# A fused graph-attention and token-mixing kernel: joint drain, reordered first loop, graph-first opening with four bias products in strips

## The chip, the cores and the metric

The kernel runs on one core of a Trainium2 chip. The metric is the device time of one execution in microseconds (us). TensorE (PE) does the matrix products and transposes, with PEld its weight loads; VectorE (DVE) and ScalarE (ACT) work on vectors and empty PSUM; GpSimd (POOL) takes powers; SyncE (SP) issues most transfers. Each engine takes its instructions in the order in which the program was written for it, and semaphores tie the engines together.

## What is computed

Inputs are `x` of 128 x 64 x 384 and a 64 x 64 adjacency matrix per graph. Two blocks follow each other, each on the layer-normed rows and with a residual sum:

```
# block 1, per graph (N=64 nodes, D=384)
q, k   = x @ W1.T + b1, x @ W2.T + b2
att    = q @ k.T / 28
dia    = softmax(where(adj == 0, NEG, att));  prior = softmax(where(adj == 0, NEG, 6 * adj))
fusion = softmax(where(adj == 0, NEG, dia * prior))
g1     = fusion @ x @ W3.T + b3
g2     = softmax(where(adj == 1, NEG, att)) @ g1 @ W4.T + b4
x1     = x + g1 + g2
# block 2, per graph (12 heads, k = 10 of 64 rows routed)
normed = ln(ln(x1)) * g + b
scores = sigmoid(normed @ Wr + br);  routed = the k rows with the lowest scores
merged = where(routed, attention(normed) @ Wo + bo, (normed + scores * pooled) @ Wm + bm)
h      = ln(x1) + merged
out    = x1 + h + gelu(ln(h) @ W1 + bf1) @ W2 + bf2
```

## The kernel before

The 8192 rows are cut into G = 16 groups of 512 rows (T = 4 tiles of 128 rows, C = 3 chunks of 128 features). There are two long stages. The first does all but the MLP, and hands its rows to DRAM; the second does the MLP (1536 wide) group by group. Precise products are made of three fp32r products of high and low parts (`split`), so a `split` over 3 chunks is nine matmuls.

The first stage is software-pipelined. `over_groups` calls, on every engine, `opening()`, then `both(a, b, nxt, far)` once per step, then `drain(15, 14)`. In a step `a` is the group whose graph block ends, `b` the group (a - 1) in block 2, `nxt` the one whose graph block begins, `far` the one that is loaded. There are 14 steps with both an `a` and a `b`, 12 of them in a hardware loop; each takes some 57 us. What overlaps is set by hand alone: by the order in which each engine's `both` calls its helpers, and by the semaphores in them.

Names that the following speaks of, for PE:

- graph block: `xt` (L1413, transposes of normed rows), `queries_t` (27 matmuls with `wa`), `twice_mapped` (36 with `w43t`), `att` (L1438), `once_mapped` (9 per tile with `w3t`), `fn_t` (L1456, transposes of the attention tile FN), `nf` (L1469), `x1_rows` (L1481);
- block 2: `nht` (L1494), `mixed` (36 with `wmr`), `keys` (9 per chunk with `wk`), `spread` (L1514, scores to all rows), `gather` (L1521, picks rows, 4 products of 32 columns each), `gather_t` (L1535), `pooled_rows` (L1528), `picked_queries` (L1543), `attn_logits` (L1554), `prob_t` (L1561), `probable_rows` (L1577), `contexts`, `scatter_t`, `context_rows`, `scatter`;
- MLP: `turn` (L300), `up` (L312), `down` (L446).

DVE and ACT hold the counterparts: `att_logits` (from L993), `att_product` (from L1014), `att_blocks` (up to L1036, which completes FN), `x1_take`, `x1_stats`, `nh_rows` (L1073), `lows` (L973), `unrouted` (L1132), `queries` (L1143), `logits` (L1153), `probabilities` (L1160) on DVE; `fn_take` (L686), `nf_take` (L693), `xt_take` (L644, L645), `k_take` (L717), `sel_rows_take` (L722), `sel_take` (L726) and the exponentials on ACT. `km_high` and `km_low` split the key and mixing weights, `v_weights` scales the value weights, `w1_low` and `w2_low` (L323, L332) the low parts of the MLP's weights.

In `opening` PE first makes the combined weights out of W1 to W4, and then group 0's graph block, between products of weights with the bias b1: `by_feature` (L1738) makes a column vector by nine matmuls with one moving column each, `r_bias` a bias row by seven products with 128 rows of output. The graph block of group 0 has no block 2 beside it.

Of the kernel before, what the change touches and what calls it, by code (L numbers as in the profile page):

```python
# [26 lines left out]
P = 128  # L27
B, L, D = 128, 64, 384
C = D // P
# [45 lines left out]
def program(nc, x, adj, gW1, gb1, gW2, gb2, gW3, gb3, gW4, gb4, g1, b1, g2, b2, Wr, br, Wq, bq, Wk, bk,  # L75
# [12 lines left out]
    with ExitStack() as ctx:  # L88
# [72 lines left out]
        picked, biasrow = rowsel[:, 0:P], rowsel[:, P:2 * P]  # L161
        bo_row, bm_row = (flat(a)[0:1, C * D:C * D + D] for a in (hid, nh))
# [15 lines left out]
        with ExitStack() as stage:  # L178
            gnn_raw = {n: sb(f"raw_{n}", [P, C, D], F32, stage) for n in ("w1", "w2", "w3", "w4")}
            w4t = sb("w4t", [P, C, D], F32, stage)  # L180
            b2_bc, b3_bc = (sb(n, [P, C, P], F32, stage) for n in ("b2_bc", "b3_bc"))
            gnn_rows = sb("gnn_rows", [1, 2, D], F32, stage)
# [94 lines left out]
        W2_AHEAD, UP_AHEAD = 8, 2  # L277
# [37 lines left out]

        def w1_high(act, c):
# [17 lines left out]
        def mlp_sync(sp):  # L334
# [16 lines left out]

            sp.wait_ge(h_stored, 16 * G)
            mlp_groups(sp, group)
            store(G - 1)
            sp.wait_ge(mlp["stored"], 16 * G)
# [22 lines left out]
        def mlp_vector(dve):  # L378
            def split_hidden(g, m, first):
                dve.wait_ge(mlp["gelu_done"], g * FC + m + 1)  # L380

                if m >= R3:
                    dve.wait_ge(mlp["out_mm"], g * (FC - 1) + m - R3 + 1)
                elif not first and m < R3 - 1:
                    dve.wait_ge(mlp["out_mm"], g * (FC - 1) + m - R3 + 2)
                elif not first:
                    dve.wait_ge(mlp["out_tile"], g * T)
                nc.vector.tensor_copy(HID[0][:, m % R3, :], hid_f[:, m % R3, :]).then_inc(mlp["h_hi"], 1)  # L388
                dve.wait_ge(mlp["h_hi"], g * FC + m + 1)
                nc.vector.tensor_tensor(HID[1][:, m % R3, :], hid_f[:, m % R3, :], HID[0][:, m % R3, :], ALU.subtract)\  # L390
                    .then_inc(mlp["h_lo"], 1)

# [21 lines left out]
            def group(g, odd, first, last, second=False):  # L414
                for m in range(FC):
                    split_hidden(g, m, first)
# [18 lines left out]
        def mlp_tensor(pe):  # L435
            def down(g, k, first):

                pe.wait_ge(mlp["h_lo"], g * FC + k + 1)
                if first:
# [24 lines left out]
            pe.wait_ge(h_ready, G * T)  # L464
            mlp_groups(pe, group)

        with ExitStack() as c1:
# [13 lines left out]
                "gnn_small_loaded small_loaded w12_loaded w34_loaded kvm_loaded qo_loaded ones_set spread_made b1_spread wa_mm w3_mm "  # L481
                "w4_mm wa_hi w3_hi w43_hi w4t_taken wa_lo w3_lo w43_mm w43_lo u_step kvm_hi kvm_lo wv_ready c_mm kv_mm br_mm bq_mm wr_step b_step u_mm "
# [40 lines left out]
            with nc.Block() as block:  # L523
                gnn_small_loads = [(cst[:, :], consts[:, 0:CONST_W])]
                gnn_small_loads += [(col[n], column(v)) for n, v in (("gb1", gb1), ("gb2", gb2), ("gb3", gb3))]
                gnn_small_loads += [(gnn_rows[0:1, i, :], row(v)) for i, v in enumerate((gb3, gb4))]
                small_loads = [(col[n], column(v)) for n, v in
                               (("g1", g1), ("b1", b1), ("bq", bq), ("bk", bk), ("bv", bv), ("wr", Wr))]
                small_loads += [(rowsel, consts[:, CONST_W:CONST_W + 2 * P]), (br_one, br), (bo_row, row(bo)), (bm_row, row(bm))]
# [3 lines left out]
                def _(sp):  # L533
# [18 lines left out]
                    def opening():  # L552
# [3 lines left out]
                        chunked(gnn_raw["w1"], gW1, "w12_loaded")  # L556
                        chunked(gnn_raw["w2"], gW2, "w12_loaded")
# [80 lines left out]
                def _(act):  # L638
# [116 lines left out]
                    def both(a, b, nxt, far):  # L755
# [10 lines left out]
                        if b is not None:  # L766
                            wm_take(b, (3,))
                            z_exp(b)
                        if a is not None:
                            fn_take(a)  # L770
                        if b is not None:
                            k_take(b, (0,))
                        if a is not None:
                            nf_take(a)
                        if b is not None:
                            k_take(b, (1,))
# [34 lines left out]
                    def drain(a, b):  # L811
# [15 lines left out]
                        st_take(b, usual, True)  # L827
                        w1_high(act, 1)
                        nht_hi(a, final)
# [46 lines left out]
                    def opening():  # L876
# [968 lines left out]
```

## Time and profile before

| | us |
|---|---|
| median of 3 runs | 1850.43 (1847.78 to 1850.9) |
| profiled execution, its own time | 1849.65 |
| its span, first to last instruction | 1847.9 |
| opening, up to `queries_t` of group 1 | 102 |
| 14 steps with two groups in work | about 56.7 each |
| drain, up to the first `down` | from 913 to 1020.6 |
| MLP | from 1020.6 to 1843.3, then the last store |

The page gives busy time by engine. A timeline row is start, duration, engine, line, operation and, in brackets, how long the engine stood idle ahead of it and what ended the wait. The granted clock of TensorE is 1.00 at 2.4 GHz and 0.50 at 1.2 GHz.

### The profile page before, as it was taken

The numbers are of one execution on the slowest core, as the hardware profiler recorded it, in microseconds if no ns is written. First come the engines' busy times: TensorE is split into PE (matmuls) and PEld (weight loads), VectorE is DVE, ScalarE is ACT, GpSimd is POOL, SyncE is SP. The second block draws the span as 40 slices with busy tenths as digits, with TensorE's granted clock in tenths as the row PEclk, the third lists the DMA queues.
The fourth block names the chain that finished last, engine by engine and source line by source line (L and its number), as shares of the span: only waits on it lengthen the run. The fifth ranks groups of instructions, "written<-read, shape, count | busy, mean of one in ns | idle before, by whom it ended". The sixth has DMA issues, their size and how long they took to land.

```text
span 1847.9 us, 34345 instructions
## 1 busy us (share of the span) xinstructions
PE 1781.8 (96%) x13400; PEld 1516.0 (82%) x13400; DVE 1131.0 (61%) x2741; ACT 652.7 (35%) x1270; POOL 72.3 (4%) x69
## 2 busy tenths in 40 slices
PE   7799999999999999999977999999999999999999
PEld 5688777887877877778865899999998999999998
DVE  3478777787777787777765544445444544444543
ACT  2344444544545444445434222222222222222221
POOL 2000000000000000000000000000000000000000
PEclk8799999999999999999987999999999999999999
DMA  5011110111101111101221111111011111111010
GB/s 147 21 38 56 39 54 34 37 54 37 54 34 44 47 54 37 53 35 37 79 77 52 52 51 52 52 51 39 29 40 45 51 51 51 51 51 51 20 50 17
DMA packets 66679, 88.90 MB, mean 48 GB/s; under 512 B 11890, under 2 KB 66164, under 8 KB 66628
## 3 DMA queue, kind: packets, MB, share of 16 engines
q1 hardware_dynamic: 64768, 87.63, 14.0%
q0 software_dynamic: 512, 0.35, 0.2%
q8 instruction: 36, 0.59, 0.1%
q10 hardware_dynamic: 1348, 0.21, 0.1%
q14 instruction: 15, 0.12, 0.0%
HBM read 50.43 MB, written 37.75 MB: 48 GB/s over the span
## 4 chain that ended last, share of the span: by engine, by line
PE 94%; DVE 3%; ACT 1%; issue 1%; DMA 1%; ACTq 0%; DVEq 0%
PE bank L1386 27%; PE bank L312 22%; PE bank L446 22%; PE bank L1577 3%; PE bank L1481 2%; PE bank L1543 2%; PE bank L1606 2%; PE bank L1554 2%; PE bank L1438 1%; PE bank L1494 1%; PE bank L1588 1%; PE bank L1413 1%; PE bank L300 1%; PE bank L1614 1%; DVE FN L1036 1%; PE bank L1521 1%
## 5 line engine op out<-in xcount | busy, mean ns | idle before, releaser
L446 PE MATMUL bank<-w2s,hid 128*128 128x384 f32 x2304 | 438.9, 338 | 3.2 <-issue 3.2
L446 PEld LDWEIGHTS bank<-w2s,hid 128*128 128x128 f32 x2304 | 406.2, 189 | 17.1 <-issue 3.8
L371 ACT ACTIVATE kT<-bank,hb 128x512 f32<-128x512 f32 x192 | 132.1, 688 | 635.2 <-PE bank L312 635.2
L388 DVE CAST hid<-kT 128x512 fp32r<-128x512 f32 x192 | 82.0, 427 | 419.8 <-ACT kT L371 419.8
L312 PE MATMUL bank<-nht,w1s 128*128 128x512 f32 x864 | 217.0, 396 | 0.0
L312 PEld LDWEIGHTS bank<-nht,w1s 128*128 128x128 f32 x864 | 161.4, 189 | 30.6 <-issue 0.6
L312 PE MATMUL bank<-wk,w1s 128*128 128x512 f32 x576 | 149.5, 394 | 0.0
L390 DVE TENSOR_TENSOR hid<-kT,hid 128x512 fp32r<-128x512 f32 x192 | 133.0, 693 | 6.6
L312 PEld LDWEIGHTS bank<-wk,w1s 128*128 128x128 f32 x576 | 106.6, 187 | 17.5
L1386 PE MATMUL bank<-w3t,xt 128*128 128x384 f32 x576 | 116.8, 347 | 0.0
L1386 PE MATMUL bank<-w43t,xt 128*128 128x386 f32 x576 | 115.0, 350 | 0.0
L1386 PEld LDWEIGHTS bank<-w3t,xt 128*128 128x128 f32 x576 | 99.4, 189 | 16.9 <-issue 16.5
L1386 PE MATMUL bank<-nht,wk 128*128 128x512 f32 x432 | 112.7, 405 | 0.0
L1386 PE MATMUL bank<-wmr,nht 128*128 128x386 f32 x576 | 107.2, 344 | 5.3 <-DVE nht L973 5.3
L1386 PE MATMUL bank<-xt,wa 128*128 128x512 f32 x432 | 107.0, 399 | 2.1 <-DVE x L1045 1.4
L1386 PEld LDWEIGHTS bank<-wmr,nht 128*128 128x128 f32 x576 | 103.8, 192 | 5.8 <-DVE nht L973 5.5
L1386 PEld LDWEIGHTS bank<-w43t,xt 128*128 128x128 f32 x576 | 101.4, 191 | 3.3
L1386 PEld LDWEIGHTS bank<-xt,wa 128*128 128x128 f32 x432 | 78.9, 188 | 19.6 <-DVE x L1045 2.1
L1386 PEld LDWEIGHTS bank<-nht,wk 128*128 128x128 f32 x432 | 77.6, 188 | 17.4 <-issue 0.6
L312 PE MATMUL bank<-wmr,w1s 128*128 128x512 f32 x288 | 82.8, 396 | 0.0
L652 ACT ACTIVATE v_sb<-bank,cols 128x512 f32<-128x512 f32 x48 | 33.0, 688 | 98.6 <-PE bank L1386 98.6
L312 PEld LDWEIGHTS bank<-wmr,w1s 128*128 128x128 f32 x288 | 54.0, 187 | 13.1
(278 smaller groups left out, 2380.4 us busy)
## 6 DMA issues: line engine op xcount, KB each, us to landing
x_in<-in_x SPq DMA_DIRECT2D x16, 768.0 KB, 4.6
x_scratch<-x SPq DMA_DIRECT2D x16, 768.0 KB, 3.6
hid<-h_scratch SPq DMA_DIRECT2D x16, 768.0 KB, 4.5
x<-x_scratch SPq DMA_DIRECT2D x16, 768.0 KB, 6.1
out<-y_sb SPq DMA_DIRECT2D x16, 768.0 KB, 3.6
h_scratch<-y_sb SPq DMA_DIRECT2D x15, 768.0 KB, 3.6
raw_w<-in_L_gnn_W SPq DMA_DIRECT2D x4, 576.0 KB, 9.8
w_raw<-in_L_ffn_W SPq DMA_DIRECT2D x3, 768.0 KB, 8.9
```

What stands on the lines that cost most here:

```text
L312: mm = nc.tensor.matmul(bank[4 + m % 2][:, :], W1S[a][:, c, m * P:(m + 1) * P], NT2B[odd][b][c], start=(c == 0 and i == 0), stop=(c == C - ...
L371: nc.scalar.activation(hid_f[:, m % R3, :], bank[4 + m % 2][:, :], ACT.Gelu, bias=hb[:, m:m + 1]).then_inc(mlp["gelu_done"], 1)
L388: nc.vector.tensor_copy(HID[0][:, m % R3, :], hid_f[:, m % R3, :]).then_inc(mlp["h_hi"], 1)
L390: nc.vector.tensor_tensor(HID[1][:, m % R3, :], hid_f[:, m % R3, :], HID[0][:, m % R3, :], ALU.subtract)\
L446: mm = nc.tensor.matmul(bank[t][:, 0:D], HID[a][:, k % R3, ts], W2S[b][:, k, :], start=(k == 0 and i == 0), stop=(k == FC - 1 and i == 2))
L652: nc.scalar.activation(t_f[:, m, :], bank[T_BANK[m]][:, :], ACT.Identity, bias=cT[:, m:m + 1]).then_inc(q["t_taken"], 1)
L1386: mm = nc.tensor.matmul(out, lhs[a][c], rhs[b][c], start=(c == 0 and i == 0), stop=(c == C - 1 and i == 2))
L1481: mm = nc.tensor.matmul(bank[X1_BANK[t]][parts(i), 0:D], TNF[:, t, i * L:(i + 1) * L], SV[:, t, i, :], start=True, stop=True)
L1543: mm = nc.tensor.matmul(w.bank[Q_BANK][:, m * GB * K:(m + 1) * GB * K], WQ[:, c, tile(m)], selT[:, c, :, 0:PICKS], start=(c == 0), stop=(c ...
L1554: mm = nc.tensor.matmul(w.bank[LG_BANK][f * S:f * S + HQ * K, b * L:(b + 1) * L], q_blk[:, b, of:of + HQ * K], w.kT[:, at:at + L], start=( ...
L1577: mm = nc.tensor.matmul(w.bank[U_BANK[2 * c + i]][:, t * H * K:(t + 1) * H * K], w.nh[r, t, tile(c)], pT[r, t, :, 0:HQ * K], start=True, s ...
L1606: mm = nc.tensor.matmul(w.bank[POOL_BANK][t * S:t * S + PICKS, 0:D], ctxT[:, c, t * PICKS:(t + 1) * PICKS], WO[:, c, :], start=False, stop ...
```

## The change

Eight things are changed; nothing of the sum that is computed is left out.

1. Opening, loads: W1 and W2 of the graph block come in 6 transfers of one chunk instead of 2, and PE's first product goes chunk by chunk (chunk loop outside).
2. Opening, row pairs: two products with one row each become one product with two rows (`gnn_rows`; `bo` and `bm` as `om_rows` with the selectors `om_at`).
3. Opening, strips: b1 with Wk, Wv, Wq and Wm, which were three `by_feature` (nine one-column products each) and three 128-row products, become 12 products of 32 columns into four strips of one bank; ACT copies the bank to `sel_rows`, three transposes give the columns, and one product with `b1_at` the row.
4. Opening, order: PE does group 0's `queries_t`, `twice_mapped`, `att` and all of `once_mapped` ahead of the bias products; DVE does `att_logits`, `att_product` and `att_blocks` of group 0 ahead of the low parts of the mixing weights; group 1's start is written out.
5. Loop, PE: `keys` chunk 0 and `spread` go ahead of `fn_t`; `nf` goes behind `keys` chunk 1; `pooled_rows` and `gather_t` go ahead of `x1_rows`; `scatter_t` goes behind `once_mapped` tile 0. ACT takes `k_take` in the matching order.
6. Drain, DVE: `both_scales` and `nh_rows` of group 15 ahead of `queries` of 14, its `lows` ahead of `logits`, `unrouted` ahead of `queries` of 15, and fewer `w2_low` in between (`W2_AHEAD` 6 for 8). ACT does `nht_hi` ahead of `w1_high(1)`.
7. MLP's start: `split_hidden` of the first hidden tile goes ahead of the last `merge`; PE waits for that merge only at its first `down`.
8. End: the last group's output goes out in 4 stores of one tile (192 KB), each as soon as it is there, for one of 768 KB.

The core of the diff, in this order: the last store and the first loads (SP), ACT's opening, the strips (PE's opening), and DVE's drain:

```diff
-            store(G - 1)
-            sp.wait_ge(mlp["stored"], 16 * G)
+            store_last(G - 1)
+            sp.wait_ge(mlp["stored"], 16 * (G - 1 + T))
...
-                        chunked(gnn_raw["w1"], gW1, "w12_loaded")
-                        chunked(gnn_raw["w2"], gW2, "w12_loaded")
+                        for c in range(C):
+                            for n, src in (("w1", gW1), ("w2", gW2)):
+                                sp.dma_start(gnn_raw[n][:, c, :], chunks(src)[:, c, :]).then_inc(q[f"w12_loaded{c}"], 16)
...
+                        exp_prior(0)
+                        v3_take(0, (0, 1))
+                        exp_att(0)
+                        v3_take(0, (2, 3))
+                        act.wait_ge(q["vec_mm"], 1)
+                        nc.scalar.copy(sel_rows[:, :], bank[6][:, 0:D]).then_inc(q["vec_taken"], 1)
+                        km_high(1)
+                        exp_product(0)
                         v_weights()
-                        v3_take(0, (0, 1))
-                        km_high(1)
-                        exp_prior(0)
-                        exp_att(0)
+                        fn_take(0)
...
+                        for c in range(C):
+                            for i, w in enumerate((raw["wk"], raw["wv"], WQ, raw["wm"])):
+                                mm = nc.tensor.matmul(bank[6][strip(i), 0:D], b1_bc[:, c, 0:S], w[:, c, :], start=(c == 0), stop=(c == C - 1))
+                        mm.then_inc(q["vec_mm"], 1)
...
                         x1_stats(a)
-                        queries(b)
                         both_scales(a)
                         nh_rows(a, final)
+                        queries(b)
+                        lows(NHT_BANK, NHT, "nht_hi", "nht_lo", a, range(C), final)
                         logits(b)
                         w1_low(dve, 0)
                         probabilities(b)
-                        lows(NHT_BANK, NHT, "nht_hi", "nht_lo", a, range(C), final)
```

Three places show the order. First PE in the opening of before, from group 0's first transposes to `fn_t`; `cols,hid`, `cols,nh` and `cols,wq` are the three `by_feature`:

```order
L1413 MATMUL bank<-cst,xn 128x128 x12
L1738 MATMUL bank<-cols,hid 128x1 x9
L1386 MATMUL bank<-xt,wa 128x512 x27
...
L1738 MATMUL bank<-cols,nh 128x1 x9
L1386 MATMUL bank<-w43t,xt 128x386 x36
L1796 MATMUL bank<-y_sb,kT 128x384 x3
...
L1738 MATMUL bank<-cols,wq 128x1 x9
L1438 MATMUL bank<-xt_f,v_sb 64x64 x24
L1805 MATMUL bank<-wo,kT 128x384 x3
L1386 MATMUL bank<-w3t,xt 128x384 x36
L1456 MATMUL bank<-cst,FN 128x128 x4
```

and PE in the opening of the changed kernel; L1827 are the strips, of which four of twelve are shown:

```order
L1447 MATMUL bank<-cst,xn 128x128 x12
L1420 MATMUL bank<-xt,wa 128x512 x27
L1420 MATMUL bank<-w43t,xt 128x386 x36
L1472 MATMUL bank<-xt_f,v_sb 64x64 x24
L1420 MATMUL bank<-w3t,xt 128x384 x36
L1827 MATMUL bank<-hid,kT 32x384
L1827 MATMUL bank<-nh,kT 32x384
L1827 MATMUL bank<-wq,kT 32x384
L1827 MATMUL bank<-y_sb,kT 32x384
...
L1834 MATMUL bank<-cst,sel_rows 128x128 x3
L1836 MATMUL bank<-sel_rows,kT 128x384
L1490 MATMUL bank<-cst,FN 128x128 x4
```

`att` (xt_f,v_sb) now follows the two big products at once, and what depends on b1 stands between `once_mapped` and `fn_t`.

Second, PE in a step of the loop, before, from the last of `mixed` to `picked_queries`:

```order
L1386 MATMUL bank<-wmr,nht 128x386 x36
L1456 MATMUL bank<-cst,FN 128x128 x4
L1386 MATMUL bank<-nht,wk 128x512 x9
L1514 MATMUL bank<-cmp,cst 128x256
L1469 MATMUL bank<-TNF,FN 64x64 x8
...
L1521 MATMUL bank<-nh,scat 32x384 x4
L1481 MATMUL bank<-SV,TNF 64x384 x8
L1535 MATMUL bank<-cst,sel_rows 128x128 x3
L1528 MATMUL bank<-y_sb,pool_w 32x384 x4
L1543 MATMUL bank<-selT,wq 128x80 x9
```

and the same stretch of the changed kernel:

```order
L1420 MATMUL bank<-wmr,nht 128x386 x36
L1420 MATMUL bank<-nht,wk 128x512 x9
L1548 MATMUL bank<-cmp,cst 128x256
L1490 MATMUL bank<-cst,FN 128x128 x4
...
L1555 MATMUL bank<-nh,scat 32x384 x4
L1562 MATMUL bank<-y_sb,pool_w 32x384 x4
L1569 MATMUL bank<-cst,sel_rows 128x128 x3
L1515 MATMUL bank<-SV,TNF 64x384 x8
L1577 MATMUL bank<-selT,wq 128x80 x9
```

`fn_t` stands 10 matmuls later, and between `gather` and `gather_t` stands `pooled_rows` where `x1_rows` stood.

Third, DVE in the drain, before, from the last statistic of group 15:

```order
L1060 TENSOR_SCALAR small<-small 128x4
L1143 TENSOR_TENSOR q_blk<-bank,cols 32x8x3x10 x4
L1065 TENSOR_TENSOR small<-small 128x4
L1073 TENSOR_SCALAR SV<-x,mvh,small 128x384 x4
L1153 TENSOR_REDUCE small<-bank 128x8
L1154 TENSOR_TENSOR kT<-bank,small 128x512
L323 TENSOR_TENSOR w1s<-w_raw,w1s 128x1536
L1160 TENSOR_REDUCE small<-kT 128x8
L1161 RECIPROCAL small<-small 128x8
L1162 TENSOR_TENSOR kT<-kT,small 128x512
L973 TENSOR_TENSOR nht<-bank,nht 128x512 x3
```

and in the changed kernel:

```order
L1082 TENSOR_SCALAR small<-small 128x4
L1087 TENSOR_TENSOR small<-small 128x4
L1095 TENSOR_SCALAR SV<-x,mvh,small 128x384 x4
L1165 TENSOR_TENSOR q_blk<-bank,cols 32x8x3x10 x4
L995 TENSOR_TENSOR nht<-bank,nht 128x512 x3
L1175 TENSOR_REDUCE small<-bank 128x8
L1176 TENSOR_TENSOR kT<-bank,small 128x512
```

The rows of group 15 (SV) and the low parts of their transposes (nht) stand ahead of group 14's logits.

## Rows read from the trace of the kernel before

**Rows 1.** The page: PE's busy time, and its granted clock in 40 slices of the span.

```profile
PE 1781.8 (96%) x13400; PEld 1516.0 (82%) x13400; DVE 1131.0 (61%) x2741; ACT 652.7 (35%) x1270; POOL 72.3 (4%) x69
PEclk8799999999999999999987999999999999999999
```

**Rows 2.** PE's waits: waiting line, releaser, us in total, times, longest.

```profile
PE bank L1456 <- DVE FN L1036: 26.6, 16, 13.8
...
PE bank L1386 <- DVE nht L973: 5.3, 1, 5.3
PE bank L1561 <- DVE SV L1162: 5.3, 1, 5.3
PE bank L446 <- issue: 3.2, 1, 3.2
```

**Rows 3.** Timeline of PE, opening.

```profile
7.61 8.41 PE L1752 MATMUL bank<-raw_w 128*128 128x384 f32 x18 [7.61 <-DMA raw_w<-in_L_gnn_W]
17.25 2.21 PE L1738 MATMUL bank<-cols,raw_w 128*128 128x1 f32 x18 [1.23 <-DVE b_bc L1272]
...
21.27 3.84 PE L1738 MATMUL bank<-cols,raw_w 128*128 128x1 f32 x18
...
39.34 0.80 PE L1777 MATMUL bank<-gnn_rows,kT 1*128 1x384 f32 x2
...
44.14 6.43 PE L1386 MATMUL bank<-xt,wa 128*128 128x512 f32 x27 [0.63 <-ACT xt_f L645]
...
53.48 8.06 PE L1386 MATMUL bank<-w43t,xt 128*128 128x386 f32 x36
...
92.34 1.11 PE L1456 MATMUL bank<-cst,FN 128*128 128x128 f32 x4 [13.85 <-DVE FN L1036]
...
102.08 6.46 PE L1386 MATMUL bank<-xt,wa 128*128 128x512 f32 x27 [1.43 <-DVE x L1045]
108.37 6.52 PE L1386 MATMUL bank<-w43t,xt 128*128 128x386 f32 x36
114.83 1.62 PE L1438 MATMUL bank<-xt_f,v_sb 128*64 128x64 f32 x48
```

**Rows 4.** Busy time by stretch: length, PE, PEld, DVE, ACT, POOL, PE's granted clock, DMA share, GB/s.

```profile
19.30:32.50 13.20, 12.85 (x49) 11.00 (x50) 4.96 (x15) 2.49 (x6) 1.04 (x1) 0.50 0.44 159
...
53.00:56.60 3.60, 3.60 (x15) 3.60 (x16) 3.42 (x16) 0.00 (x0) 1.01 (x1) 0.54 0.02 5
```

**Rows 5.** Timeline of DVE, opening: the attention of group 0.

```profile
82.13 0.42 DVE L993 TENSOR_TENSOR att_sb<-bank,small 128x256 f32<-128x256 f32 x1
...
91.44 0.85 DVE L1036 TENSOR_TENSOR FN<-prior,small 64x256 f32<-64x256 f32 x2
```

**Rows 6.** Timeline of PE, one step of the loop.

```profile
528.28 0.66 PE L1456 MATMUL bank<-cst,FN 128*128 128x128 f32 x4 [0.85 <-DVE FN L1036]
...
535.43 2.35 PE L1386 MATMUL bank<-nht,wk 128*128 128x512 f32 x9
537.71 0.85 PE L1521 MATMUL bank<-nh,scat 128*32 128x384 f32 x8
```

**Rows 7.** Timeline of ACT, the same step.

```profile
534.99 0.58 ACT L644 CAST xt<-bank 128x512 fp32r<-128x512 f32 x1
...
538.67 0.54 ACT L722 COPY sel_rows<-bank 128x384 f32<-128x384 f32 x1
```

**Rows 8.** Timeline of DVE, drain.

```profile
942.42 1.66 DVE L1143 TENSOR_TENSOR q_blk<-bank,cols 32x240 f32<-32x240 f32 x4 [3.46 <-PE bank L1543]
...
944.30 1.65 DVE L1073 TENSOR_SCALAR SV<-x,mvh,small 128x384 f32<-128x384 f32 x4
...
956.08 1.88 DVE L973 TENSOR_TENSOR nht<-bank,nht 128x512 fp32r<-128x512 f32 x3
```

**Rows 9.** Timeline of SP: the last store.

```profile
1843.88 0.38 SPq L350 DMA_DIRECT2D out<-y_sb  x1
```

**Rows 10.** Transfers of the loop, 150 to 900: count, size, us from issue to landing.

```profile
adj_in<-in_adj SPq DMA_DIRECT2D x13, 128.0 KB, 3.9
```

More of the change, by code:

```diff
@@ L415, in group @@
                 for m in range(FC):
-                    split_hidden(g, m, first)
+                    if not first or m > 0:
+                        split_hidden(dve, g, m, first)
                     if first and W2_AHEAD + m < FC:
@@ L438, in down @@
                 pe.wait_ge(mlp["h_lo"], g * FC + k + 1)
+                if first and k == 0:
+                    pe.wait_ge(h_ready, G * T)
                 if first:
@@ L1360, in opening @@
                         x_stats(1)
-                        key_and_value_bias()
                         km_low(0)
+                        att_logits(0)
+                        x_rows(1)
+                        att_product(0)
+                        att_blocks(0)
                         km_low(1)
                         router_column()
+                        key_and_value_bias()
+                        query_weights()
+                        xt_lo(1)
+                        x1_take(0, range(T))
+                        x1_stats_open(0, 0)
+                        x1_stats_open(0, 1)
+                        x1_stats(0)
                         dve.wait_ge(q["rb_mm"], 1)
                         nc.vector.tensor_copy(r_bias[:, :], bank[4][:, 0:D]).then_inc(q["b_step"], 1)
-                        query_weights()
-                        x_rows(1)
-                        att_logits(0)
-                        both(0, None, 1, 2)
+                        x_and_bias(1)
+                        masks(1)
+                        xt_lo_wrap(1)
+                        x_stats(2)
+                        both_scales(0)
+                        nh_rows(0)
+                        att_logits(1)
+                        hid_rows(0)
+                        x_rows(2)
                     over_groups(dve, opening, both, drain)
@@ L1625, in both @@
                             mixed(b, range(T))
+                        if b is not None:
+                            keys(b, (0,))
+                            spread(b)
                         if a is not None:
@@ L1628, in both @@
                         if b is not None:
-                            keys(b, (0,), late=lambda: nf_inputs(a))
-                            spread(b)
+                            keys(b, (1,), late=lambda: nf_inputs(a))
                         elif a is not None:
@@ L1641, in both @@
                             gather(b)
+                            pooled_rows(b)
+                            gather_t(b)
                         if a is not None:
@@ L1780, in opening @@
                         xt(0, first=True)
+                        pe.wait_ge(q["u_step"], 3)
+                        queries_t(0, range(C))
+                        twice_mapped(0, range(T))
+                        att(0)
+                        once_mapped(0, range(T))
                         pe.wait_ge(q["kvm_loaded"], 48)
@@ L1806, in opening @@
                         mm.then_inc(q["rb_mm"], 1)
-                        once_mapped(0, (0, 1))
-                        both(0, None, 1, 2)
+                        queries_t(1, range(C))
+                        twice_mapped(1, range(T))
+                        att(1)
+                        once_mapped(1, (0, 1))
                         pe.wait_ge(q["kvm_lo"], 2 * C)
```

131 lines of the change are left out of this document (67 added, 64 removed).

## The prediction

> **What bounds the kernel now.** I read the page first: PE is busy 96% of the span, and its granted clock is below full in three places only, the first tenth of the span and around the middle [rows 1]. The MLP and the loop are thus a stream of matmuls that no edit here shortens; what can go is idle time and half-speed time of PE. The list of waits says where PE idles [rows 2]: 26.6 us ahead of `fn_t` (L1456) in 16 waits, of which one of 13.85 lies in the opening and fifteen of (26.6 - 13.85) / 15 = 0.85 in the steps and the drain; then single waits of the drain, 5.3, 5.3 and 3.2. Timelines of the opening, one step and the drain tell who is late [rows 3, 5 to 8]. The profiled execution took 1849.65 us, 1.75 outside its span of 1847.9, and is 0.8 under the median of 1850.43. I sum against 1849.65.
>
> **Opening, loads by chunk: a small loss.** PE's first product starts at 7.61, once W1 and W2 are there, and ends at 16.02; then PE waits until 17.25 for DVE's spread of the small bias vectors [rows 3]. That wait stays where it is, so an earlier first product ends earlier and buys nothing. It costs something: PE then stands idle for some 6 us instead of 1.2. In the trace the granted clock was 0.50 from 19.3 to 32.5 [rows 4], after that idle time and one-column products. The nine one-column products at 17.25 took 2.21 us, the same at half clock 3.84 [rows 3]. If the clock is low already at 17.25, I lose 3.84 - 2.21 = 1.6; bounds 0 and 3. I take 1.6. The two-row product saves one of 0.80 [rows 3].
>
> **Opening, order.** Group 0's `queries_t` started at 44.14 [rows 3]; now at 44.14 + 1.6 - 0.8 = 44.9 (the `by_feature` that stood ahead of it hid a wait for ACT's copies, which decide). At full clock it takes 6.4, `twice_mapped` 6.5 and `att` 1.6, as for group 1 [rows 3], so `att` ends at 59.4. Before, DVE began `att_logits` only at 82.13, since the low parts of both weight matrices stood ahead, and had FN ready 10.2 us later, at 92.29 [rows 5]. Two paths lead to FN now. By DVE: 59.4 + 10.2, and up to 1 for `x_rows` of group 1 in between, is 70.6. By ACT, whose queue has `exp_product` behind the copy of the strips and `km_high(1)`: PE does the four tiles of `once_mapped` (36 matmuls, 6.5, as at 108.37 [rows 3]) until 65.9 and the strips until 68.4; the copy and three scalings of about 0.54 each, as L722 [rows 7], end at 70.6; the exponential and `att_blocks` (its last pair 0.85 [rows 5]) take about 2, an estimate. So `fn_t` starts near 72.6 instead of 92.34: 19.7 earlier. What is behind `fn_t` up to group 1's `queries_t` took 102.08 - 92.34 = 9.7 [rows 3], set by ACT's copies and DVE's `x1_take`; the `bv_rows` product (once 2.5 us on PE's path) now lies beside that. From 102.08 on, the order is as before. The strips and all products with b1 stand under the wait for FN, whose remaining idle I put at 1 us. If that cover were gone, they would cost about 5 us.
>
> Strips: four products of 32 columns in strips of one bank are what `gather` does, 0.85 us for four [rows 6]; three rounds take 2.5. Were they to run one after the other at some 0.7 each, 12 would take 8.4, a case below. The Trainium skill, "TensorEngine Tiling (Array Packing)", section Tiling Modes, says that changing the tiling mode drains TensorE. The trace has such a change at `gather`: `keys` ahead of it starts 2.28 us before it at 535.43 and its busy time is 2.35 [rows 6], so no drain of more than 0.1 us is seen there; by the rule as by the row, two changes here would cost some 0.2.
>
> A last correction is the clock. `twice_mapped` at 53.48 took 8.06 where group 1's took 6.52; no idle time stood ahead of it, and its first part ran at a granted clock of 0.54 [rows 3, 4]: one-column products ahead of it were enough. Such a fall may still come, at the start of `queries_t` (idle some 2 us ahead, where a `by_feature` stood) or behind `fn_t`; each costs up to 1.6. I take 1.2 off: the opening gives **18.5**, between 14 (three falls) and 20.5 (none, and no loss at the loads).
>
> **Loop.** `fn_t` waited 0.85 in each step. Now `keys` chunk 0 (2.35 long [rows 6]) and `spread` stand ahead, longer than the wait, so the wait goes. What is late next is ACT. `gather_t` needs ACT's copy `sel_rows`, which stands behind the six copies of `xt_take`: they begin at 534.99, and the copy runs from 538.67 to 539.21 [rows 7]. PE's `gather` began at 537.71 [rows 6]; `x1_rows` hid the copy. Now only `pooled_rows` does, with the same shapes as `gather` (0.79 from start to start each): `gather_t` could start at 537.71 + 1.58 = 539.29, and the copy is there at 539.21 or, with the semaphore and `nf_take` directly ahead of `xt_take`, up to 0.15 later. I take 0.1 lost per step: 14 x (0.85 - 0.1) = **10.5**. Bounds: 14 x 0.85 = 11.9, and nothing, or 1 lost, if the copy comes 0.9 late. `spread` goes up by 0.4 and needs DVE's `score_diag`; it is behind FN by 0.9, and FN was ready at 528.2, so it is there about when `spread` starts (529.4). On DVE, `x1_take` waits longer, but `queries` behind it waits for PE anyway. `scatter_t` behind `once_mapped` tile 0 delays ACT's copies by some 0.2, where PE has work.
>
> **Drain.** Group 15's `nh_rows` stood behind `queries` (1.66) on DVE and began at 944.30; POOL's power was done before `queries` began at 942.42 [rows 8], so it moves up by 1.9. Its `lows` at 956.08 stood behind `logits`, a `w1_low` and `probabilities` [rows 8], and that is PE's wait of 5.3 for `nht` [rows 2]; now they follow ACT's copies, and are done while PE runs `attn_logits` of group 14. 1.9 + 5.3 = 7.2. The wait of 5.3 for SV (L1561) was DVE's `unrouted` and `merge` standing ahead of group 15's `logits`; one goes up under PE's `picked_queries`, and a `w2_low` pair leaves the chain: 1.3 more. The wait of 3.2 ahead of the first `down` [rows 2] was `merge` and then `split_hidden` (1.1); the split moves ahead: 1.0. Sum **9.5**, between 6 (the clock, already low there, eats a third) and 12 (SV's wait gone further). The six `w2_low` left until the MLP meet one `down` each of over 2 us.
>
> **Last store.** It is issued at 1843.88, and the span ends at 1847.9 [rows 9]: 4.0 for 768 KB. Now only a quarter is left at that point. If all 4.0 were data, 3.0 would go; a transfer of 128 KB lands in 3.9 [rows 10], and by that nothing goes. I take **1.5**. The Trainium skill, "DMA: Bandwidth & Descriptors", section Bandwidth, asks for at least 1 MiB per transfer and measures 32% efficiency at 64 KB; no row here shows a 192 KB store, and by that rule the four would run less efficiently and could give back the 1.5, within the range.
>
> **Sum.** 18.5 + 10.5 + 9.5 + 1.5 = 40.0; 1849.65 - 40.0 = 1809.7.
>
> **Rivals.** (A) *The loop's wait moves and does not go.* `gather_t` waits for ACT in each step, if ACT's copy is 0.5 to 0.9 later than I have it. For it: 0.08 us of slack in my count [rows 6, 7]. Against it: the semaphores' order leaves ACT no added work in the step. Loss up to 11: 1820.
> (B) *The strips do not overlap, or the chain over ACT is longer.* ACT's copy waits for all 12, with `exp_product` behind it in its queue, so 8.4 - 2.5 = 6 us would go into the chain to FN: 1816. Against it: `gather`'s 0.85 [rows 6].
> (C) *Slower: the clock falls in each step.* `gather`, `pooled_rows`, `gather_t`, `x1_rows` and `picked_queries` now stand in a row, all small. If PE's granted clock went to 1.2 GHz there, work that takes 3.3 us at full clock would take 6.6, and 14 such delays of 3.3 are 46: 1810 + 46 = 1856. It decides from 40 / 14 = 2.9 us per step on. Where it did happen, behind one-column products, it cost 8.06 - 6.52 = 1.5 [rows 3]. Against it: the clock is full through all steps of before [rows 1], with nearly the same small products.
> (D) *No effect*, as if FN's lateness just moved: would need the opening to give nothing though DVE's 82.13 has no data reason. 1849.
>
> **How the numbers follow.** Forecast 0.72, A 0.12, B 0.10, C 0.03, D 0.03. The likeliest time is 1810. The range takes the forecast's bounds, 1849.65 less 47 (20.5, 11.9, 12 and 3) and less 30 (14, 9.5, 6 and 0), and reaches up over B and A: 1802 to 1823. What a measurement of this kernel can tell from no change is about 0.2%, 3.7 us. Faster 0.94 (forecast, A, B), same 0.03 (D), slower 0.03 (C).
>
> **What would show it.** After: `fn_t`'s wait in the steps gone from the list, and `gather_t` (L1569) in it with at most 2 us in all; group 0's `fn_t` near 73 and group 1's `queries_t` near 83; PE idle from 11 to 17 and a low clock from there; the strips at 2.5 us; the three single waits of the drain [rows 2] down from 13.8 to about 6; the last store's landing about 2.5 us behind its issue. Wrong, if a new wait in each step stands under A's or C's name, or if `queries_t` of group 1 is later than 88.

## The result, and the profile after

The median of four runs is 1796.93 us (1794.84 to 1798.21), against 1849.49 (1847.78 to 1850.9) for four runs of the kernel before: a ratio of 0.9715, 95% interval 0.9698 to 0.9732. That is 52.6 us saved where I forecast 40, and 5 us below the low end of my range. The profiled span fell from 1847.9 to 1794.1, by 53.8. The same landmarks on PE in both traces split it:

| stretch | before | after | saved | forecast |
|---|---|---|---|---|
| start to `queries_t` of group 1 | 102.08 | 80.05 | 22.0 | 18.5 |
| from there to `once_mapped`, third tile, in the drain (913.06, 876.26) | 810.98 | 796.21 | 14.8 | 10.5 |
| from there to the first `down` | 107.51 | 94.64 | 12.9 | 9.5 |
| the first `down` and the `up` behind it | 6.79 | 4.24 | 2.55 | 0 |
| rest of the MLP, to the last product's start | 811.41 | 811.41 | 0 | 0 |
| from the last `down` to the end of the span | 9.13 | 7.55 | 1.6 | 1.5 |

The page of the changed kernel, PE's busy time and the granted clock in 40 slices:

```profile
PE 1762.3 (98%) x13365; PEld 1500.9 (84%) x13365; DVE 1134.9 (63%) x2739; ACT 653.8 (36%) x1271; POOL 72.4 (4%) x71
PEclk8999999999999999999998999999999999999999
```

PE's waits after, as in [rows 2]:

```profile
...
PE bank L1595 <- DVE SV L1184: 3.9, 1, 3.9
...
PE bank L455 <- issue: 2.1, 1, 2.1
PE bank L1490 <- DVE FN L1058: 1.8, 2, 1.0
...
PE bank L1595 <- DVE kT L1184: 1.4, 1, 1.4
```

The wait for FN went from 26.6 us in 16 waits to 1.8 in two (L1490 was L1456): one is left in the opening and one in the drain, none in the loop. `gather_t` (L1569) does not appear; it does wait, but too briefly for the list (below). PE was busy for 19.5 us less than before (1781.8 to 1762.3). Some 6 of these are work that the change took away: the products with b1 and those with single rows, as far as items 2 and 3 of the change touch them, took 11.5 us in the opening of before and take 5.2 now. The other 13 are neither a wait nor work taken away, but the same products, faster at the full clock or overlapped more (busy time counts two products that overlap only once). My sum had no such term.

The opening of the changed kernel on PE, as in [rows 3]:

```profile
4.99 4.21 PE L1786 MATMUL bank<-raw_w 128*128 128x384 f32 x6 [4.99 <-DMA raw_w<-in_L_gnn_W]
9.41 5.01 PE L1786 MATMUL bank<-raw_w 128*128 128x384 f32 x12 [0.21 <-DMA raw_w<-in_L_gnn_W]
15.25 2.14 PE L1772 MATMUL bank<-cols,raw_w 128*128 128x1 f32 x18 [0.83 <-DVE b_bc L1292]
18.54 2.18 PE L1779 MATMUL bank<-cst,raw_w 128*128 128x128 f32 x9 [1.15 <-DMA raw_w<-in_L_gnn_W]
...
42.72 6.43 PE L1420 MATMUL bank<-xt,wa 128*128 128x512 f32 x27 [2.56 <-ACT xt_f L656]
...
63.42 0.51 PE L1827 MATMUL bank<-hid,kT 128*32 128x384 f32 x1
63.42 0.51 PE L1827 MATMUL bank<-nh,kT 128*32 128x384 f32 x1
...
69.54 1.11 PE L1490 MATMUL bank<-cst,FN 128*128 128x128 f32 x4 [0.95 <-DVE FN L1058]
...
72.38 2.82 PE L1447 MATMUL bank<-cst,xn 128*128 128x128 f32 x12
...
80.05 2.30 PE L1420 MATMUL bank<-xt,wa 128*128 128x512 f32 x8
```

Group 0's `queries_t` starts 1.4 us earlier than before; I had it 0.8 later. The strips' first four products start within 0.02 us of each other; two of them are shown. `fn_t` stands at 69.54 (forecast 72.6), and `queries_t` of group 1 at 80.05 (forecast 83.6). Behind `fn_t`'s wait of 0.95 the twelve products on `xn` took 2.82, where with that wait gone they take 1.53 (below). That is half clock, and the rows by stretch say so:

```profile
70.00:76.00 6.00, 5.33 (x36) 4.07 (x36) 4.52 (x19) 3.79 (x9) 0.00 (x0) 0.50 0.01 3
76.00:78.00 2.00, 2.00 (x16) 0.77 (x12) 1.71 (x4) 0.81 (x3) 0.00 (x0) 0.99 0.00 0
```

(The columns are those of [rows 4]; the granted clock is third from the end.)

In the loop the step that took 56.67 us takes 55.60. PE at `fn_t`, changed kernel:

```profile
547.18 6.53 PE L1420 MATMUL bank<-wmr,nht 128*128 128x386 f32 x36
553.55 2.25 PE L1420 MATMUL bank<-nht,wk 128*128 128x512 f32 x9
555.64 0.61 PE L1548 MATMUL bank<-cmp,cst 128*128 128x256 f32 x2
556.09 0.60 PE L1490 MATMUL bank<-cst,FN 128*128 128x128 f32 x4
```

Before, the same 36 products of `mixed` started at 520.90, and `fn_t` 7.38 later [rows 6]: 6.53 of work and 0.85 idle. Now the next product starts 6.37 behind `mixed`'s start. The wait cost 7.38 - 6.37 = 1.01 and not 0.85: a product that waits can't start while the one ahead of it ends, and that overlap (0.16) was lost too.

`gather_t` still waits for ACT's copy, 0.12 us in each step. In the step before, `pooled_rows` ends at 507.96 + 0.83 = 508.79, the copy at 508.33 + 0.53 = 508.86, and `gather_t` starts at 508.91. First PE, then ACT:

```profile
507.96 0.83 PE L1562 MATMUL bank<-y_sb,pool_w 128*32 128x384 f32 x8
508.91 0.55 PE L1569 MATMUL bank<-cst,sel_rows 128*128 128x128 f32 x3
```

```profile
508.33 0.53 ACT L733 COPY sel_rows<-bank 128x384 f32<-128x384 f32 x1
```

The drain on PE, group 14's end and the first `down`:

```profile
903.38 2.21 PE L1577 MATMUL bank<-selT,wq 128*128 128x80 f32 x18 [0.80 <-ACT selT L737]
905.43 1.61 PE L1528 MATMUL bank<-cst,SV 128*128 128x128 f32 x12
907.48 1.99 PE L1588 MATMUL bank<-kT,q_blk 128*30 128x64 f32 x96 [0.45 <-DVE q_blk L1165]
909.40 3.46 PE L1420 MATMUL bank<-wmr,nht 128*128 128x386 f32 x18
914.21 0.66 PE L1595 MATMUL bank<-cst,kT 128*128 128x128 f32 x4 [1.36 <-DVE kT L1184]
...
970.90 2.32 PE L455 MATMUL bank<-w2s,hid 128*128 128x384 f32 x12 [2.14 <-issue]
973.05 2.25 PE L313 MATMUL bank<-nht,w1s 128*128 128x512 f32 x9
```

### The profile page after: what moved, and what is told of

Same layout as the page of the kernel before. It is cut to its first block, busy times and chain, and to the rows that moved or that the text cites. A ratio compares the mean times of both kernels' runs of the same rounds, so it can differ in the third digit from the quotient of the medians.

```text
span 1794.1 us, 34282 instructions
## 1 busy us (share of the span) xinstructions
PE 1762.3 (98%) x13365; PEld 1500.9 (84%) x13365; DVE 1134.9 (63%) x2739; ACT 653.8 (36%) x1271; POOL 72.4 (4%) x71
## 4 chain that ended last, share of the span: by engine, by line
PE 92%; ACT 5%; DVE 1%; issue 1%; DMA 1%; SPq 0%; POOL 0%; ACTq 0%; DVEq 0%
PE bank L1420 27%; PE bank L313 22%; PE bank L455 22%; PE bank L1611 3%; PE bank L1515 2%; PE bank L1640 2%; PE bank L1577 2%; PE bank L1588 2%; PE bank L1472 1%; ACT xt_f L656 1%; PE bank L1622 1%; PE bank L301 1%; ACT xt L655 1%; PE bank L1528 1%; ACT kT L728 1%
## 5 line engine op out<-in xcount | busy, mean ns | idle before, releaser
L313 PEld LDWEIGHTS bank<-wk,w1s 128*128 128x128 f32 x576 | 106.6, 187 | 17.5
```

Source lines behind the costliest of these rows:

```text
L313: mm = nc.tensor.matmul(bank[4 + m % 2][:, :], W1S[a][:, c, m * P:(m + 1) * P], NT2B[odd][b][c], start=(c == 0 and i == 0), stop=(c == C - ...
```

## Experiments

**The loop, all of it or `fn_t` alone.** Both are the kernel before with one part of the change. The first has the whole new order of the loop on PE and ACT, the second only this, with ACT's `k_take` in the matching order:

```diff
+keys(b, (0,))
+spread(b)
 fn_t(a)
-keys(b, (0,), late=lambda: nf_inputs(a))
-spread(b)
-nf(a)
-keys(b, (1,))
+keys(b, (1,), late=lambda: nf_inputs(a))
+nf(a)
```

> The kernel before with the change's reorder of the loop alone (PE's and ACT's steps); opening, drain and last store as before. Theory 1 (a wait costs more than its idle time, since the matmul behind it no longer overlaps the one ahead: 7.38 us from mixed to fn_t before, 6.37 from mixed to keys after, 1.01 for a wait of 0.85): 14 steps give about 14.8, so 1849.5 - 14.8 = 1834.7. Rival (each wait was worth its 0.85, and the rest of what the steps gained came with the changed opening or drain): 11.9, 1837.6.

> The kernel before with fn_t and nf moved one keys chunk back (and ACT's k_take with them), but gather, x1_rows and scatter_t where they were. Theory 1: nearly all of the loop's gain is the vanished wait, one step lasts 1.0 less (55.66 for 56.67), 14 steps give 14. Rival (moving pooled_rows and gather_t ahead of x1_rows and scatter_t back has a gain of its own of 0.2 per step): 11.9 here.

The whole loop order gave 1834.38 us, ratio 0.992 (0.9901 to 0.9938), and a loop of 900.24 - 104.28 = 795.96 us instead of 810.98: 15.0 for 14 steps, 1.07 per step. `fn_t` alone: 1837.01, and 900.91 - 105.31 = 795.60. So the loop's gain is the move of `fn_t`, all of it; the new places of `gather_t`, `pooled_rows` and `scatter_t` are worth nothing that shows. With `fn_t` alone PE has no idle time left in these 795.60 us; with the whole order it stands idle for 1.5 of 795.96, as it waits ahead of `gather_t`, and its busy time is 1.2 shorter by overlap. The expected 14 to 15 us came (15.0 and 15.4), and the rivals' 11.9 did not. The rows with `fn_t` alone read as those of the changed kernel, 6.36 from `mixed` to `keys`:

```profile
516.43 6.53 PE L1385 MATMUL bank<-wmr,nht 128*128 128x386 f32 x36
522.79 2.25 PE L1385 MATMUL bank<-nht,wk 128*128 128x512 f32 x9
```

**The drain's moves undone, one by one and together.** The changed kernel, with group 15's nh rows behind `queries` again, or its low products behind `probabilities` again:

```diff
-both_scales(a)
-nh_rows(a, final)
 queries(b)
+both_scales(a)
+nh_rows(a, final)
 lows(NHT_BANK, NHT, "nht_hi", "nht_lo", a, range(C), final)
```

```diff
-lows(NHT_BANK, NHT, "nht_hi", "nht_lo", a, range(C), final)
 logits(b)
 w1_low(dve, 0)
 probabilities(b)
+lows(NHT_BANK, NHT, "nht_hi", "nht_lo", a, range(C), final)
```

> The changed kernel with queries ahead of both_scales and nh_rows in DVE's drain again; lows stays ahead of logits. Measured from picked_queries of group 14 to prob_t of group 14 on PE (21.9 us before, 10.8 changed). Theory 2 (the drain's extra gain is the granted clock, which fell to 0.50 in the wait of 2.5 us for nh_rows and stayed low over nht, attn_logits and mixed): 1.9 of delay and 5 for the clock, about 17.5. Rival (the clock follows the long wait for nht alone, which stays gone here): 1.9 later only, 12.7, at full clock.

> The changed kernel with lows of group 15 behind logits and probabilities in DVE's drain again; nh_rows stays ahead of queries. The same stretch of PE. Theory 2: nht and attn_logits at full clock (1.6 and 2.0 us), mixed starts 5.4 late and its 18 matmuls take 5.4 for 3.5 at half clock; prob_t's wait of 1.4 goes: about 16.8. Rival (the clock had fallen for the small products themselves): nht and attn_logits at half clock here too, 3.3 each.

> The changed kernel with both moves of the drain undone (queries(b) ahead of the nh rows, and the low products behind the probabilities), logits(a) and the early split kept. Theory (a wait costs its idle time and, where the clock falls behind it, the second half of what follows at 0.5): picked_queries to prob_t about 20 to 22 us as in before (21.91) against 10.83 in after; the first down and up at half clock again (4.18 and 2.98 in before); in all 10 to 12 us, span 1804 to 1806. Rival (only the idle time counts, 2.46 + 5.35 - 1.8 = 6.0, and the clock is as in after by chance of the run): span about 1800.

| | median or single time | `picked_queries` to `prob_t` | idle in it |
|---|---|---|---|
| before | 1849.49 | 21.91 | 2.46 + 5.35 |
| both undone | 1808.03 | 20.82 | 2.46 + 5.35 |
| lows late | 1802.75 | 16.66 | 0.45 + 5.35 |
| nh rows late | 1800.79 | 15.06 | 2.46 + 1.36 |
| after | 1796.93 | 10.83 | 0.45 + 1.36 |

PE with both undone:

```profile
909.00 3.35 PE L1528 MATMUL bank<-cst,SV 128*128 128x128 f32 x12 [2.46 <-DVE SV L1095]
912.28 2.61 PE L1588 MATMUL bank<-kT,q_blk 128*30 128x64 f32 x96
920.24 5.08 PE L1420 MATMUL bank<-wmr,nht 128*128 128x386 f32 x18 [5.35 <-DVE nht L995]
...
981.26 3.64 PE L455 MATMUL bank<-w2s,hid 128*128 128x384 f32 x12 [2.14 <-issue]
```

And its granted clock there:

```profile
908.00:912.00 4.00, 3.00 (x12) 0.50 0.01 4
...
920.00:924.00 4.00, 3.76 (x12) 0.51 0.01 2
```

(Span slice, PE busy with its count, granted clock, DMA share, GB/s.) Both moves bring 9.99 us, of which the idle time accounts for 7.81 - 1.81 = 6.0. The other 4.0 is the same work, longer behind each wait, where the granted clock was 0.50 or on its way back: 3.35 instead of 1.61, 2.61 instead of 1.99, 5.08 instead of 3.46. "Nothing but the idle time counts" would have given a span of about 1800; it was 1806.0. The two moves do not lean on each other: alone they cost 4.2 and 5.8, and 4.2 + 5.8 = 10.0. With the nh rows late the clock was back in time for `mixed` (3.46), so the stretch took 15.06, between the expected 17.5 and its rival's 12.7; with the lows late `nht` and `attn_logits` ran at full clock and `mixed` took 5.41, which gives the expected 16.8 nearly (16.66). Each of these three is one execution. The first `down` is another matter. It took 3.64 here, 3.02 with only the lows late, 2.34 with only the nh rows late, and 2.32 in the changed kernel; behind the old wait of 3.20 it took 4.18 in before and with `fn_t` moved alone, but 2.32 with the whole loop order, whose drain is the old one. With the drain unchanged and the strips in another order (below) it took 3.55. So its speed varies among executions without a cause in the drain that shows, and the 2.55 us of that stretch are in part chance.

**Loads by chunk undone.** PE's first product has its old order again too.

```diff
-for c in range(C):
-    for n, src in (("w1", gW1), ("w2", gW2)):
-        sp.dma_start(gnn_raw[n][:, c, :], chunks(src)[:, c, :]).then_inc(q[f"w12_loaded{c}"], 16)
+chunked(gnn_raw["w1"], gW1, "w12_loaded0")
+chunked(gnn_raw["w2"], gW2, "w12_loaded0")
```

> The changed kernel with its first weight loads as whole tensors again: gW1 and gW2 by one transfer each, and the first 27 products wait for both. Chunk theory (what the record of after suggests): the first product starts near 14.3 us, where it stood at 14.40 in before, and not at 4.99; the 27 products then end near 23.5 instead of 14.4, of which some is hidden, since the transposes of w3 waited 1.15 us for a transfer at 18.5 in after. The first queries_t moves from 42.72 to about 46.5 to 48, and the span grows by 4 to 5 us, to about 1798.5. My forecast's theory: chunks cost 1.6 us, so the span falls to about 1792.5. Between them: no change, 1794, if the loads of w3 and w4 bind either way.

1796.34 us, span 1794.4: no difference, the third of the cases expected. Neither my forecast's loss of 1.6 nor the gain of 4 to 5 came. PE with whole loads:

```profile
7.57 7.98 PE L1785 MATMUL bank<-raw_w 128*128 128x384 f32 x18 [7.57 <-DMA raw_w<-in_L_gnn_W]
...
18.19 2.14 PE L1778 MATMUL bank<-cst,raw_w 128*128 128x128 f32 x9 [0.24 <-DMA raw_w<-in_L_gnn_W]
...
42.61 7.88 PE L1419 MATMUL bank<-xt,wa 128*128 128x512 f32 x27 [2.53 <-ACT xt_f L655]
```

The first product starts 2.6 later, and the products end about 1 us later (15.5 against 14.4), not at 23.5 as the chunk theory said, which had taken 14.40 for their start in before, where they start at 7.61 [rows 3]. Either way PE then waits for w3 and w4, which land near 18. The record to watch was that transfer, in both traces.

**Strips in another order.** The same products, by strip and not by chunk:

```diff
-for c in range(C):
-    for i, w in enumerate((raw["wk"], raw["wv"], WQ, raw["wm"])):
+for i, w in enumerate((raw["wk"], raw["wv"], WQ, raw["wm"])):
+    for c in range(C):
```

> The changed kernel with the order of the twelve strip products turned round: product outermost, chunk inside, so that three products of one strip follow each other before the next strip begins. The same work. Theory of overlap (strips side by side run together when neighbours in the queue differ in strip): the twelve took 2.1 us in after, four abreast; in this order only the neighbours at the change of strip can meet, so they take 4 to 8 us and the span grows by 2 to 6 us, to 1796 to 1800. Rival B of the prediction (they never overlapped, and the shorter rows alone made them cheap): nothing changes, 1794.

1801.54 us, span 1799.6. In the changed kernel the strips take 65.49 - 63.42 = 2.07; here:

```profile
65.59 1.16 PE L1827 MATMUL bank<-hid,kT 128*32 128x384 f32 x3
66.27 0.51 PE L1827 MATMUL bank<-nh,kT 128*32 128x384 f32 x1
...
68.61 1.13 PE L1827 MATMUL bank<-y_sb,kT 128*32 128x384 f32 x3
69.67 0.83 PE L1830 MATMUL bank<-cols,kT 128*128 128x1 f32 x6
```

69.67 - 65.59 = 4.08, 2.0 more. The overlap is real, and its loss in part costs 2 us in this place. Of the other 3.5 us, 2.2 lie ahead of the strips (65.59 against 63.42; `queries_t` of group 0 took 8.02 for 6.43 at a low clock) and 1.2 in the first `down`, 3.55 for 2.32: both vary among executions of the same code. Even in this order strips overlap where one meets the next: the first row of `hid` ends at 66.75, and `nh` starts at 66.27. In the changed kernel the first records of a strip start 0.35 apart (63.42 and 63.77), so 24 of them one by one would take some 8 us, an estimate, and the overlap is worth 6 in all. Rival B is excluded: the overlap is what makes the strips cheap.

**GpSimd's memsets behind the spread.** DVE's six small products took 4.01 us after, 1.27 before, one of them 3.17.

```diff
+pool.wait_ge(q["spread_made"], 1)
 nc.gpsimd.memset(scat[:, :, :], 0.0)
```

> The changed kernel with GpSimd's three memsets behind VectorE's spread of the gnn rows. Theory (VectorE and GpSimd exclude each other at SBUF): the six products of ones and a column take about 1.27 us as in before, not 4.01, and TensorE's spread at 15.25 loses its wait of 0.83; the time is unchanged or up to 0.8 us shorter, since the transposes behind it wait for a transfer anyway (18.54, 1.15). Rival (VectorE's long instruction waits for something else, the landing of a row or instruction loading): it still takes about 4 us.

On DVE, 1.45 us instead of 4.01. First the changed kernel, then this one, then the run with both drain moves undone, where the memsets have their old place and DVE starts at the same moment:

```profile
11.09 4.01 DVE L1292 TENSOR_SCALAR b_bc<-kT,cols 128x128 f32<-128x128 f32 x6 [9.58 <-DMA gnn_rows<-in_L_gnn_b]
```

```profile
9.71 1.45 DVE L1293 TENSOR_SCALAR b_bc<-kT,cols 128x128 f32<-128x128 f32 x6 [8.20 <-DMA gnn_rows<-in_L_gnn_b]
```

```profile
9.70 4.56 DVE L1292 TENSOR_SCALAR b_bc<-kT,cols 128x128 f32<-128x128 f32 x6 [8.19 <-DMA gnn_rows<-in_L_gnn_b]
```

So the memsets' place matters: at the same start, 4.56 us with them in front and 1.45 without. In the seven executions of the changed opening where the spread was long, it was one product that took 3.2 to 3.5 us and ended within 0.2 us of the memsets, whose last ends at 12.45 + 1.72 = 14.17 in the changed kernel. That the two engines exclude each other is not shown by this. The profile has the memsets start at 12.17 in all of these runs, this one included, and the long product begin at 10.8 to 11.2; starts on GpSimd are rough in it. In two executions with the memsets in their old place, where the spread began at 9.07 and 9.21, it took only 1.92 and 1.73. The move gave no time (1798.6), since PE then waited 3.50 instead of 1.15 for w3. The 1.7 above the median came with a clock that rose 2 us later; one execution can't tell it from that. The Trainium skill, "SBUF — State Buffer", section Who interferes with whom, says that VectorE in a 2-port mode and GpSimd share a pair of ports as an exclusive lock, and the one that comes second waits for the whole instruction. The 4.56 against 1.45 fits that; the recorded starts don't show who came second.

**One last store.**

```diff
-store_last(G - 1)
-sp.wait_ge(mlp["stored"], 16 * (G - 1 + T))
+store(G - 1)
+sp.wait_ge(mlp["stored"], 16 * G)
```

> The changed kernel with the last group's output stored by one transfer again. Theory: the stretch from the last down product's start to the end goes back from 7.55 us to about 9.1 (9.13 in before), span about 1.5 us longer than after's where the opening's clock is alike; the single 768 KB transfer lands about 3.6 us after its issue against 2.0 for each quarter. Rival (the four issues in a row bind as much as the bytes): the stretch stays within 0.4 us of 7.55.

1797.24, span 1795.2, and from the last `down` to the end 1795.2 - 1786.15 = 9.05 us against 7.55: 1.5, as expected. The span differs by less, 1.1, since this execution's opening was 0.35 shorter (79.70). After, the transfers of the output (count, size, us from issue to landing):

```profile
out<-y_sb SPq DMA_DIRECT2D x15, 768.0 KB, 3.6
out<-y_sb SPq DMA_DIRECT2D x4, 192.0 KB, 2.0
```

**More of the same.** If a wait costs more than its idle time, the ones that are left should pay too. Three moves in the changed kernel: on ACT `exp_product(0)` goes ahead of `km_high(1)`; `up(0, 2)` goes ahead of the first `down`; in the drain `keys(b, 0)` and `spread` go ahead of `fn_t`, with ACT's `k_take`. The first two were also run alone, the third was not.

```diff
+exp_product(0)
 km_high(1)
-exp_product(0)
```

> The changed kernel with exp_product(0) ahead of km_high(1) on ScalarE in the opening. Theory: fn_t of group 0 waited 0.95 for FN, whose chain goes over that exponential; its idle goes, and 0.2 of overlap with it, and if the half-clock stretch behind it (70 to 76 us in after) gets shorter, up to 1.3 more; queries_t of group 1 between 77.5 and 79.2 instead of 80.05, median 1794.5 to 1796. Rival (v_weights and km_high(1) are then late for bv_rows and the matrices of group 1): queries_t of group 1 waits, 1797 or more.

```diff
-W2_AHEAD, UP_AHEAD = 6, 2
+W2_AHEAD, UP_AHEAD = 6, 3
 scatter(a, final)
+up(pe, 0, 0, 2, True)
```

> The changed kernel with up(0, 2) ahead of the first down alone; up products take no part of that wait. Theory: the wait of 2.1 ahead of the first down (for the nh rows' last landing and the split hidden part, put down to issue) is filled by 2.3 us of products that would come later anyway, so the drain gives 2.1, and the median is near 1794.8; that the first down may run at a higher clock is worth at most 0.2 more, since it took 2.32 in after. Rival (the wait is on something that comes later because the products do): 1796.9, no change.

```diff
+keys(b, (0,))
+spread(b)
 fn_t(a)
-spread(b)
-keys(b, (0,))
```

> The changed kernel with three more moves of the same sort: in the drain keys(b, 0) and the spread stand ahead of fn_t as in the loop (their waits were 0.85 and 0.41), up(0, 2) stands before the first down, whose wait was 2.1, and exp_product(0) stands ahead of km_high(1) on ScalarE in the opening. Theory (a short wait on TensorE costs its idle time and some lost overlap, 1.0 for 0.85): drain 1.4 to 1.6 less, first down 1.5 to 2.1 less, opening 0 to 0.9 less, in all 3 to 4.5 us: about 1793 us, ratio to before about 0.9695. Rival (the waits move on: what VectorE and ScalarE deliver late, is late for the next product as well): less than 1 us gained, 1796 to 1798.

The exponential first: 1792.81 (four runs, ratio 0.9694, 0.967 to 0.9718), span 1791.1, where 1794.5 to 1796 was expected. The opening on PE:

```profile
68.79 0.65 PE L1490 MATMUL bank<-cst,FN 128*128 128x128 f32 x4
70.24 0.68 PE L1503 MATMUL bank<-TNF,FN 64*64 64x64 f32 x16 [0.80 <-ACT TNF L697]
70.86 1.53 PE L1447 MATMUL bank<-cst,xn 128*128 128x128 f32 x12
...
77.48 4.70 PE L1420 MATMUL bank<-xt,wa 128*128 128x512 f32 x19
```

The idle time of 0.95 ahead of `fn_t` is gone, and so is the half clock: 0.65 instead of 1.11, 1.53 instead of 2.82. Its stretch:

```profile
70.00:76.00 6.00, 5.62 (x45) 3.01 (x46) 4.94 (x20) 4.20 (x10) 0.00 (x0) 1.00 0.01 3
```

0.50 in the changed kernel, 1.00 here. `queries_t` of group 1 is 2.57 earlier, for 0.95 of idle time. It happened again in the kernel with all three moves (77.53). The twelve products on `xn` took 1.53 in both, and 2.44 to 2.82 in all nine executions that kept the wait of 0.92 to 0.96, so this is no chance of one execution. The `up` alone: 1793.27 (four runs, 0.9696, 0.9672 to 0.972; expected 1794.8), span 1792.3; from the loop to the last `down` it saves 2.1, the wait and no more, as expected, since that `down` was at full clock already. All three: 1793 was expected, and it is **1790.93** (five runs, 1788.2 to 1792.86; ratio 0.9688, 0.9671 to 0.9705), the fastest of all here. Its drain shows the third move: from the third tile of `once_mapped` to `picked_queries` of group 14 it takes 25.48 us instead of 27.12, 1.6 less, as expected. The three intervals overlap, and so do they with the changed kernel's (0.9698 to 0.9732), and the medians come from different chips. So their order isn't settled by the times; that each is under 1796.93 fits the traces.

## Why the prediction was wrong, by its steps

**The sign held, and most of the mechanism.** FN's wait went from the loop and fell from 13.85 to 0.95 in the opening, `gather_t` waits for ACT by the 0.1 that was forecast and no more (rival A), strips overlap (B), the clock stays full in the loop (C: 1.00 in every stretch between), and the order did what it says (D). Four of the six stretches gained more than was forecast.

**The step that failed: the waits of the loop and the drain were priced at their idle time.** PE's idle time fell about as forecast in both. What the sum put at nothing is that the same products then keep PE busy for less time: 4.5 us less in the loop, by overlap, and 4.4 less in the drain and 2.55 behind it, by the clock. The opening's miss has other causes, above all the loads.
- *Loop, 10.5, is 14.8.* I took 14 x (0.85 - 0.1). PE's idle time in the stretch went from 11.9 to 1.6, by 10.3, so that sum was right, with the 0.1 for `gather_t` in it. The missing 4.5 is busy time: a step kept PE busy for 55.82 us before and 55.48 after, with the same products. 0.16 of it is the overlap lost at the wait; most of the rest are short products that now stand next to their like (`pooled_rows` starts 0.66 to 0.68 behind `gather`, where the product behind `gather` started 0.79 behind it). My upper bound of 11.9 was the idle time alone, and it should have been wider.
- *Drain, 9.5, is 12.9 and 2.55 more.* Of the 12.9, idle time is 8.4, somewhat under the 9.5 forecast (6.0 of 7.2 between `picked_queries` and `prob_t`, 5.26 to 3.87 ahead of group 15's `prob_t`, 3.20 to 2.14 ahead of `down`); the other 4.4 is busy time. I used the low clock of [rows 1] only to make the gain smaller ("eats a third"), when it was the reason to make it larger: without the waits, the half-speed stretches behind them go too. In before, 12 + 96 + 18 product records took 3.35 + 3.35 + 5.43 = 12.13 us; after, 1.61 + 1.99 + 3.46 = 7.06. That is 5.1; products further on gave some of it back (`attn_logits` of group 15 took 3.55 for 2.70). The first `down` and `up` at full clock are the 2.55, in part chance, as the runs above show.
- *Opening, 18.5, is 22.0.* The 3.5 splits as follows. 2.2 lie ahead of group 0's `queries_t` (42.72, forecast 44.9), of which 1.6 was my loss at the loads. It rested on a mistake: I wrote that PE would stand idle from 11 on, though products that take 8.41 us [rows 3] and start near 5 last until 13 or 14. With the loads undone, the term is 0. The other 0.6 goes with the landing of w3, which now sets the pace: the product of both matrices (L1805) starts at 27.80, where it stood at 28.56. Then 0.9 in the chain to `fn_t`, where the strips took 2.1 for my 2.5 and ACT's steps less than I gave them, and 0.4 behind it: I had allowed 1.2 for the clock on top of 9.7, and it took 10.5. The 0.8 more is `x1_rows`, 3.24 for 2.80 as the low clock lasted into it, and the `bv_rows` product, which I had beside this stretch: it takes 1.75 from its start to `queries_t`, where a wait of 1.43 was.

**What held.** The last store: 1.58 for 1.5, between rows of 0 and 3. The strips: 2.07 for 2.5. The split and `merge`: the wait ahead of the first `down` fell by 1.06 for 1.0. Group 15's nh rows and lows: both waits went, as the two runs that bring each back show.

**How much of the 53.8 is luck of one execution.** Group 1's `queries_t` started between 79.70 and 81.07 in six executions with the changed kernel's opening, and at 102.08, 104.28 and 105.31 in three with the old one. So the opening gives 21.0 to 25.6 whichever two are compared, and its 22.0 is not a lucky draw. The one stretch that is, in part, is the first `down`'s 2.55. The 52.6 rest on four runs each.

## What to carry over

Price a wait of TensorE as its idle time, plus the overlap lost at its edge (0.16 us here), plus the half-clock time of the work behind it where the granted clock was low there, and read the last from the same products' rows at both speeds. Where short products follow, that third part can be as large as the idle time, or larger: 0.95 us of idle time cost 2.57 in all. When a record starts earlier, find the transfer or engine that is late next before giving the time a sign.

## What was not expected of the hardware

- **The clock falls behind quite short idle times and comes back at varying moments.** 0.95 us ahead of `fn_t` and small products around it were followed by a granted clock of 0.50 (1.2 GHz) from 70 to 76, and without them it was 1.00. `queries_t` of group 0, behind the same 2.5 us of waiting, took 6.43 or 6.44 in four executions and 7.77 to 8.02 in seven others of the same instructions. In the Trainium skill, "TensorE: Matmul & The Clock Gate", Part 1, the number of slow products at the start of one kernel differs from run to run. These traces agree that it varies, 6.43 against 8.02 for the same products, and have it 43 us behind the start too.
- **DVE's spread was held up while GpSimd's memsets were due**, 4.01 us for work of 1.27 to 1.45. It cost nothing only because a transfer was later still.
- **192 KB of output land in 2.0 us, 768 KB in 3.6**, and with four stores the span ended 1.5 us sooner behind the last `down` than with one. The 192 KB size did not take the gain back.
